# Graph attention on one core: the low pass of weights times V over the full array, between transposes

**Trace summary.** The page is one execution under the profiler, slowest core; times in us unless marked ns, Lnnn a source line. Parts: engine busy times, 40 slices in busy tenths (PEclk is TensorE's granted clock), DMA queues, the critical chain, the costliest instruction groups (busy, mean ns, idle before and its releaser), DMA issues.

```text
span 3196.2 us, 75817 instructions
## 1 busy us (share of the span) xinstructions
PE 3143.9 (98%) x21440; PEld 2498.0 (78%) x21440; DVE 2713.1 (85%) x6840; ACT 2514.4 (79%) x4665; POOL 1042.4 (33%) x1072
## 2 busy tenths in 40 slices
PE   8979999999999999999999999999999999999998
PEld 4438888888887888888888888888888888888886
DVE  3348888888888888888888888888888888888886
ACT  3338888888887888888888888888888888888887
POOL 0013332333233233323332333233233334433432
PEclk9989999999999999999999999999999999999999
DMA  9994323322354233233336322332237133223320
GB/s 286 326 313 151 120 83 128 128 109 94 128 158 173 115 131 128 78 122 130 122 106 219 128 103 100 128 128 91 109 140 237 72 129 128 98 102 131 125 74 19
DMA packets 143676, 430.82 MB, mean 135 GB/s; under 512 B 22304, under 2 KB 97056, under 8 KB 125728
## 3 DMA queue, kind: packets, MB, share of 16 engines
q1 hardware_dynamic: 132256, 392.75, 34.4%
q0 software_dynamic: 11392, 37.76, 3.4%
HBM read 359.14 MB, written 67.11 MB: 133 GB/s over the span
## 4 chain that ended last, share of the span: by engine, by line
PE 88%; DMA 2%; ACT 1%; issue 1%; DVE 1%; POOL 0%; SPq 0%; ACTq 0%; DVEq 0%; POOLq 0%
PE ps_t L621 31%; PE ps_oy L637 15%; PE ps_s L606 14%; PE ps_s L607 14%; PE ps_oy L643 10%; PE ps_oy L653 3%; DMA vb_sb<-vb_scr 2%; ACT high_w L692 1%; ACT L692 0%; DVE low_w L770 0%; DVE row L756 0%; ACT row L684 0%; POOL total L555 0%; SPq L493 0%; POOL total L544 0%
## 5 line engine op out<-in xcount | busy, mean ns | idle before, releaser
L756 DVE CUSTOM_DVE_ANT_0 row<-ps_s,mask 128x512 f32<-128x512 f32 x2048 | 1404.8, 686 | 304.9 <-PE ps_s L607 284.9
L692 ACT CAST high_w<-ps_t 128x512 fp32r<-128x512 f32 x2048 | 1186.7, 589 | 491.5 <-PE ps_t L621 490.6
L770 DVE TENSOR_TENSOR low_w<-ps_t,high_w 128x512 bf16<-128x512 f32 x2048 | 1406.2, 687 | 32.5 <-ACT high_w L692 29.7
L621 PE MATMUL ps_t<-ident,row 128*128 128x128 f32 x8192 | 1287.1, 280 | 1.2 <-ACT row L684 1.2
L684 ACT ACTIVATE row<-row,nmax 128x1024 f32<-128x1024 f32 x1024 | 1187.2, 1159 | 50.8 <-DVE nmax L764 50.8
L621 PEld LDWEIGHTS ps_t<-ident,row 128*128 128x128 f32 x8192 | 905.5, 140 | 205.6 <-issue 199.7
L606 PE MATMUL ps_s<-k_sb,q_hl 128*128 128x512 f32 x2048 | 979.5, 478 | 12.5 <-PEq L135 10.7
L637 PEld LDWEIGHTS ps_oy<-high_w,v_sb 128*128 128x128 f32 x4096 | 768.3, 188 | 172.9 <-issue 6.1
L113 POOL TENSOR_SCALAR mask<-stage 128x4096 bf16<-128x4096 f32 x128 | 461.3, 3604 | 1327.4 <-DVE ext L756 1326.6
L637 PE MATMUL ps_oy<-high_w,v_sb 128*128 128x256 f32 x4096 | 847.5, 289 | 4.7 <-DMA vb_sb<-vb_scr 4.7
L607 PE MATMUL ps_s<-k_sb,q_lh 128*128 128x512 f32 x2048 | 804.7, 393 | 0.0
(11 more groups left out here) (46 smaller groups left out, 1137.6 us busy)
## 6 DMA issues: line engine op xcount, KB each, us to landing
stage<-in_adj_dram SPq DMA_DIRECT2D x126, 2048.0 KB, 11.4
v_scr<-v_hl SPq DMA_DIRECT2D x32, 512.0 KB, 4.4
q_hl<-q_scr SPq DMA_DIRECT2D x256, 64.0 KB, 2.3
q_lh<-q_scr SPq DMA_DIRECT2D x256, 64.0 KB, 2.3
v_sb<-v_scr SPq DMA_DIRECT2D x8, 2048.0 KB, 10.8
y_scr<-total POOLq DMA_DIRECT2D x48, 256.0 KB, 2.6
k_sb<-k_scr SPq DMA_DIRECT2D x12, 1024.0 KB, 9.8
total<-y_scr POOLq DMA_DIRECT2D x48, 256.0 KB, 8.0
```

The lines of the kernel that those rows point to most:

```text
L621: last = nc.tensor.transpose(ps_t[t % T_RING][:, k, b * P:(b + 1) * P], row[h][b][:, (2 * j + k) * P:(2 * j + k + 1) * P], ident[:])
L692: nc.scalar.copy(high[t % TRING][:], ps_t[t % T_RING][:]).then_inc(high_done, 1)
L756: nc.vector.tensor_tensor_reduce(row[h][b][:, c * S_W:(c + 1) * S_W], ps_s[m % S_RING][:], mask[b][:, c * S_W:(c + 1) * S_W], 1.0, 3e38, A ...
L770: nc.vector.tensor_tensor(low[t % TRING][:], ps_t[t % T_RING][:], high[t % TRING][:].bitcast(F32), ALU.subtract).then_inc(low_done, 1)
```

**Timings so far.**

| what | value |
|---|---|
| median of the runs | 3196.14 us |
| span of the profiled execution | 3196.2 us |
| PE busy | 3143.9 us (98%) |
| DVE busy | 2713.1 us (85%) |
| ACT busy | 2514.4 us (79%) |
| POOL busy | 1042.4 us (33%) |
| chain that ended last | PE 88%, DMA 2%, ACT 1%, DVE 1% |
| mean of one weight load | 140 ns for a transpose (L621), 188 ns for the high part (L637), 108 ns for the low part (L643) |
| mask, one 128x4096 tile on POOL (L113) | 3604 ns, 128 of them |
| DMA share in the first 200 us | 0.96 to 1.00 |

**Computes.**

```python
adj = jnp.maximum(adj, jnp.eye(n))
keys    = jnp.einsum('nj,hjk->hnk', x, Wks)       # x: 4096 x 256
queries = jnp.einsum('nj,hjk->hnk', x, Wqs)
values  = jnp.einsum('nj,hjk->hnk', x, Wvs)
atts = jnp.einsum('hqk,hmk->hqm', queries, keys) / 64 ** 0.5
atts = softmax(atts - 1e16 * (1.0 - adj)[None, :, :], axis=-1)
y = jnp.einsum('hqm,hmk,hko->qo', atts, values, Wo)
out = layernorm(x + y, axis=-1)
```

**Patch.** V's bfloat16 copy becomes [V high, V low], 128 columns wide, so that the low pass is an ordinary matmul over the full array whose 128 outputs add to the same accumulator as the high pass. The two low matmuls of a step are placed between the transposes of that step. The order in a step is now: two score matmuls; transpose, low, transpose, low; transpose, transpose; two high matmuls. The projections make and store the second bfloat16 half with one more VectorE subtraction for each of 32 tiles. The adjacency rows are staged as half rows of 2048 in three buffers instead of two whole rows, GpSimd makes the mask in two halves of a row, and the diagonal is mended afterwards in the bfloat16 mask, with three small operations in place of five.

```diff
@@ attention, TensorE @@
-            def times_v(i, t):
+            def high_times_v(i, t):
...
                 for k in range(2):
                     nc.tensor.matmul(ps_oy[h][:, 0, :], v_sb[h][:, 2 * j + k, :], high[t % TRING][:, k, :],
                                      start=(j == 0 and k == 0), stop=False)
-                if j % 2 == 1:
+
+            def low_times_v(i, t, k):
+
+                h, j = t // STEPS, t % STEPS
+                if k == 0:
                     pe.wait_ge(low_done, RS * i + (t + 1))
-                    for u in (t - 1, t):
-                        for k in range(2):
-                            last = nc.tensor.matmul(ps_oy[h][k * DK:(k + 1) * DK, 0, :],
-                                                    vb_sb[h][:, 2 * (u % STEPS) + k, :], low[u % TRING][:, k, :],
-                                                    start=False, stop=(j == STEPS - 1 and u == t))
-                    last.then_inc(pv_done, 2)
+                last = nc.tensor.matmul(ps_oy[h][:, 0, :], vb_sb[h][:, 2 * j + k, :], low[t % TRING][:, k, :],
+                                        start=False, stop=(j == STEPS - 1 and k == 1))
+                if k == 1:
+                    last.then_inc(pv_done, 1)
...
             def steps(i, n, scoring=True):
                 for s in range(n):
-                    for part, lag in ((times_v, PV_LAG), (turn, LAG)):
-                        if s >= lag and scoring:
-                            part(i, s - lag)
-                        elif s < lag and due(i):
-                            part(i - 1, s - lag + RS)
                     if scoring:
                         scores(i, s)
+
+                    for k in range(2):
+                        lagged(turn, LAG, i, s, scoring, 0, k)
+                        lagged(low_times_v, PV_LAG, i, s, scoring, k)
+                    for b in range(QB):
+                        lagged(turn, LAG, i, s, scoring, 1, b)
+                    lagged(high_times_v, HIGH_LAG, i, s, scoring)
@@ lags (LAG = STEPS + 3) @@
+    HIGH_LAG = LAG + 2
     PV_LAG = LAG + 3
@@ projections, VectorE @@
                         nc.vector.tensor_tensor(v_hl[u][:, :, t, 1, :], heads(ps_v[t % 2]),
-                                                v_hl[u][:, :, t, 0, :].bitcast(F32), ALU.subtract).then_inc(v_low, 1)
+                                                v_hl[u][:, :, t, 0, :].bitcast(F32), ALU.subtract)
+                        nc.vector.tensor_tensor(v_bf[u][:, :, t, 1, :], heads(ps_v[t % 2]),
+                                                v_bf[u][:, :, t, 0, :], ALU.subtract).then_inc(v_low, 1)
@@ make_mask, GpSimd @@
+    for k in range(HALVES):
+        pool.wait_ge(sh.adj_in[b][k], 16 * n + 16)
+        if k == 0 and due(n):
+
+            pool.wait_ge(sh.masked, 2 * QB * S_ROW * (n - 1) + (QB + b + 1) * S_ROW)
+        pool.sem_inc(sh.pool_held, 1)
+        nc.gpsimd.tensor_scalar(sh.mask[b][:, k * half:(k + 1) * half], stage_of(sh, b, k)[:], -1.0, -BIG,
+                                ALU.add, ALU.mult).then_inc(sh.half_made, 1)
+    diag = sh.mask[b][:, bass.ds(g * QB * P + b * P, P)]
...
+    nc.gpsimd.tensor_tensor(sh.over[:], diag, sh.ident[:], ALU.mult).then_inc(sh.diag_done, 1)
...
+    nc.gpsimd.tensor_scalar(sh.over[:], sh.over[:], 0.0, None, ALU.max).then_inc(sh.diag_done, 1)
...
+    nc.gpsimd.tensor_tensor(diag, diag, sh.over[:], ALU.subtract).then_inc(sh.mask_ready, 1)
@@ attention, loads @@
+                sp.wait_ge(half_made, HALVES * QB * (i + 1))
+                for b, k in ((0, 0), (0, 1), (1, 0)):
+                    load_adj(sp, sh, adj_rows, g, b, k)
...
+                    if h == 0:
+
+                        sp.wait_ge(half_made, HALVES * QB * (i + 1) + 1)
+                        load_adj(sp, sh, adj_rows, g, 1, 1)
```

More of the change, by code:

```diff
@@ L37 @@
 QB = 2
-DIAG = 5
+HALVES = 2
+DIAG = 2
 def due(n):
@@ L57, in __init__ @@
         self.ident = sb("ident", [P, P])
-        self.off_diag = sb("off_diag", [P, P])
-        self.own = sb("own", [P, P])
-        self.kept = sb("kept", [P, P])
+        self.over = sb("over", [P, P], BF16)
         self.k_sb = [sb(f"k_sb{h}", [P, N], F32R) for h in range(2)]
@@ L63, in __init__ @@
         self.q_lh = [sb(f"q_lh{h}", [P, G], F32R) for h in range(2)]
-        self.stage = [sb(f"stage{b}", [P, N]) for b in range(QB)]
+        self.stage = [sb(f"stage{k}", [P, N // HALVES]) for k in range(3)]
         self.mask = [sb(f"mask{b}", [P, N], BF16) for b in range(QB)]
         self.qk_in = [sem(f"qk_in{h}") for h in range(2)]
-        self.adj0_in = [sem(f"adj0_in{b}") for b in range(QB)]
-        self.adj_in = [sem(f"adj_in{b}") for b in range(QB)]
+        self.adj_in = [[sem(f"adj_in{b}{k}") for k in range(HALVES)] for b in range(QB)]
+        self.half_made = sem("half_made")
         self.diag_done = sem("diag_done")
@@ L84, in load_q, with stage_of @@
         sp.dma_start(sh.q_lh[h][half, :].bitcast(F32), src[1 - s]).then_inc(sh.qk_in[h], 16)
-def make_mask(nc, pool, sh, n, g, b):
[L89 to L95, removed]
-    done = DIAG * (QB * n + b)
-    nc.gpsimd.tensor_copy(sh.own[:], diag).then_inc(sh.diag_done, 1)
-    nc.gpsimd.tensor_tensor(sh.kept[:], diag, sh.off_diag[:], ALU.mult).then_inc(sh.diag_done, 1)
+def stage_of(sh, b, k):
+    return sh.stage[(HALVES * b + k) % 3]
@@ new lines, in load_adj @@
+def load_adj(sp, sh, adj_rows, g, b, k):
+    half = sh.stage[0].shape[1]
+    sp.dma_start(stage_of(sh, b, k)[:], adj_rows[g, b, :, k * half:(k + 1) * half]).then_inc(sh.adj_in[b][k], 16)
+def make_mask(nc, pool, sh, n, g, b):
+    half = sh.stage[0].shape[1]
+    S_ROW = HALVES * half // BANK
+    for k in range(HALVES):
[6 more added lines that the diff above has]
+    diag = sh.mask[b][:, bass.ds(g * QB * P + b * P, P)]
+    done = DIAG * (QB * n + b)
+    pool.wait_ge(sh.half_made, HALVES * (QB * n + b + 1))
+    pool.sem_inc(sh.pool_held, 1)
+    nc.gpsimd.tensor_tensor(sh.over[:], diag, sh.ident[:], ALU.mult).then_inc(sh.diag_done, 1)
+    pool.wait_ge(sh.diag_done, done + 1)
+    pool.sem_inc(sh.pool_held, 1)
+    nc.gpsimd.tensor_scalar(sh.over[:], sh.over[:], 0.0, None, ALU.max).then_inc(sh.diag_done, 1)
@@ L149, in projections @@
         v_hl = [sb(f"v_hl{u}", [P, H, CB, 2, DK], F32R) for u in range(2)]
-        v_bf = [sb(f"v_bf{u}", [P, H, CB, DK], BF16) for u in range(2)]
+        v_bf = [sb(f"v_bf{u}", [P, H, CB, 2, DK], BF16) for u in range(2)]
         ps_x = [ctx.enter_context(nc.psum_tensor(f"ps_x{c}", [P, BANK], F32)) for c in range(CD)]
@@ L192, in _ @@
                     pool.dma_start(xin[u][:], xd[2 * r + u]).then_inc(x_in[u], 16)
-            nc.gpsimd.tensor_scalar(sh.off_diag[:], ident[:], -1.0, 1.0, ALU.mult, ALU.add).then_inc(ident_done, 1)
-            pool.wait_ge(ident_done, 2)
             for b in range(QB):
@@ L206, in _ @@
             v_blocks = v_scr.rearrange("h p b k -> b p h k")
+            adj_rows = adj.rearrange("(g b p) n -> g b p n", b=QB, p=P)
             def store(t, part, n, src):
@@ L221, in chunk @@
                 n = 2 * r + u
-                for b in range(QB):
-                    sp.dma_start(sh.stage[b][:, bass.ts(n, BANK)],
-                                 adj[b * P:(b + 1) * P, bass.ts(n, BANK)]).then_inc(sh.adj0_in[b], 16)
                 for kind, t in in_turn(TILES, CB):
@@ L238, in chunk @@
                 sp.dma_start(vb_scr[:, :, bass.ts(n, CB), :].rearrange("h p b k -> p h b k"),
-                             v_bf[u][:]).then_inc(v_stored[u], 16)
+                             v_bf[u][:].rearrange("p h b s k -> p h b (s k)")).then_inc(v_stored[u], 16)
             with sp.Fori(0, CHUNKS // 2 - 1) as r:
@@ L243, in _ @@
                 chunk(r, 1)
+            for b, k in ((0, 0), (0, 1), (1, 0)):
+                load_adj(sp, sh, adj_rows, 0, b, k)
             for s in range(RING):
@@ L250, in _ @@
                 chunk(CHUNKS // 2 - 1, u)
+            sp.wait_ge(sh.half_made, 1)
+            load_adj(sp, sh, adj_rows, 0, 1, 1)
             for u in range(2):
@@ L335, in chunk @@
                         nc.scalar.copy(v_hl[u][:, :, t, 0, :], heads(ps_v[t % 2]))
-                        nc.scalar.copy(v_bf[u][:, :, t, :], heads(ps_v[t % 2])).then_inc(v_high, 1)
+                        nc.scalar.copy(v_bf[u][:, :, t, 0, :], heads(ps_v[t % 2])).then_inc(v_high, 1)
                         continue
@@ L416, in attention @@
     NORMED = ROUNDS - GROUPS
-    ident, k_sb, q_hl, q_lh, stage, mask = sh.ident, sh.k_sb, sh.q_hl, sh.q_lh, sh.stage, sh.mask
-    qk_in, adj_in, mask_ready, masked = sh.qk_in, sh.adj_in, sh.mask_ready, sh.masked
+    ident, k_sb, q_hl, q_lh, mask = sh.ident, sh.k_sb, sh.q_hl, sh.q_lh, sh.mask
+    qk_in, half_made, mask_ready, masked = sh.qk_in, sh.half_made, sh.mask_ready, sh.masked
     with ExitStack() as ctx:
@@ L427, in attention @@
         v_sb = [sb(f"v_sb{h}", [P, N // P, 2 * DK], F32R) for h in range(2)]
```

(35 more changed lines are left out.)

**Estimate beforehand.** TensorE was taken to bound attention, busy 998 of 1000 us, with VectorE's 892 as floor. Saving 0.08 to 0.14 us over 2048 steps gave 165 to 290 us; 220 us was taken, so 2975 us, range 2890 to 3110 us.

**Effect.** New time over old: 1.0061, so slower.

The change makes the kernel slower: 3215.14 us (median of 4 runs, 3214.73 to 3216.51) against 3196.17 us, a ratio of 1.0061 with a 95% interval of 1.0047 to 1.0074. That is 19 us more, where 221 us less had been forecast.

A forecast was written before the change was run, and what follows sets the result against it.

The forecast's parts named there:

- a weight load probably holds each one up by 0.03 us: Attention step's transposes: 0.09 us each against 0.06 us at the high pass's pace; the load hides behind a low matmul.
- the 0.07 to 0.11 us a step that were to be hidden: Attention step: gain counted from hiding the transposes' weight loads behind the low matmuls placed between them.
- the switching: TensorE's low pass: price of changing to the narrow tiling and back, 0.15 us, part of which was to be saved.
- 1.14 + 0.24 = 1.38 us: Attention step: 1.14 us without a low pass, plus 0.24 us for two wide low matmuls in every step.
- by itself that gives back nothing: Wide low pass: two matmuls of 0.12 us add 0.24 us a step, against 0.245 us for the narrow ones.
- The rival that was named: Attention step: 0.15 us switching belongs to bfloat16 between float32 matmuls, paid twice; 1.68 us, about 3800 us; slower, chance 0.14.
- some new bubbles: Attention stage: new gaps expected with VectorE 95% busy or more; 220 us taken from a gain of 165 to 290.
- move little: Projections (one more VectorE operation, twice the bfloat16 bytes) and GpSimd's mask (busy 340 of 1000 us): little effect on time.

**Why the prediction was wrong.**

**What was forecast.** A step was to fall from 1.38 to 1.24-1.30 us and the kernel by 220 us to 2975 us. The step measured 1.354 us and the kernel took 3215.1 us, 19 us more than before. The first scores come 12.7 us later; rounds 2 to 47 give back 10.9 us in all; the rounds that also do the layer norm (49 to 62) cost 16.0 us.

**The step that failed: "a weight load probably holds each one up by 0.03 us. Behind a low matmul that load is hidden".** The forecast took 0.09 us for a transpose, from four of them starting 0.36 us before the scores. That start is not when the fourth transpose is done: in the kernel before the two score matmuls behind it took 0.54 us until the next instruction, in the kernel after, behind a high matmul, 0.46 us. The missing 0.08 us belonged to the last transpose. Each costs 109 ns, in both kernels, between low matmuls or between transposes. With the low pass moved back behind the transposes and all else as changed, the step took 1.358 us, against 1.354. So of the 0.07 to 0.11 us a step that were to be hidden, 0.004 us were. The sum had a slip besides: two low matmuls that hide 0.03 us each give 0.06 us, not 0.07 to 0.11; and the switching, which it takes off once more, is not in 1.14 + 0.24 = 1.38 us to begin with.

**What the wide low pass is worth.** The forecast put a wide low matmul at 0.12 us, "by itself that gives back nothing", and that was nearly right. It measures 109 ns, four in two steps 0.44 us, against 0.49 us for the narrow pass with its changes of tiling: that is the 0.03 us by which the step fell. It costs its columns: with 128 instead of 256 streamed it took 56 ns. The Trainium skill gives the spacing of matmuls, counted without weight loads, as their columns over 2.4 GHz plus 2.5 ns ("TensorE: Matmul & The Clock Gate", section "Back-to-back issue gap"). The 56 and 109 ns of the low matmuls agree with it, though each brings a weight load; the 109 ns of a transpose of 128 columns do not. For a stream in which every matmul has its load the same section states about 81 ns at 128 columns, and the 56 ns measured here are less. The changed kernel with the order of the kernel before inside a step took 3179.6 us, and with neither wide pass nor copy, the staging alone changed, 3192.8 us: the wide pass brings 13 us net, after the price of its copy at the start.

**The rival that was named did not come.** bfloat16 matmuls between float32 ones were to cost 0.15 us of switching each time. Low matmul to transpose and back is 109 ns either way, no more than between transposes. The switching before belonged to the narrow tiling: 0.33 us from the start of the high pass to that of the low one, where a high pass takes 0.24 us before transposes, and also before the wide low pass in the old order. The Trainium skill says that a change of tiling mode drains TensorE ("TensorEngine Tiling (Array Packing)", section "Key Properties"); the trace of before shows no drain as such but fits: the first narrow weight load starts only with its matmul (both at 1507.95 us), while the load for a transpose behind a high pass starts 0.1 us ahead of its matmul.

**The main cause of the slower time is the new order in a step, above all the interleaving, that is, the low matmuls between the transposes.** Putting the old order back, with the wide low pass kept, took the kernel from 3215.1 to 3179.6 us, 16.6 us below the kernel before. Of these 35.5 us, 28.7 are the interleaving: with only the low pass moved behind the transposes it took 3186.5 us. The two low matmuls make the last transpose of a step 0.22 us later. After an output projection ScalarE scales y, falls behind, and rounds the turned tiles late; VectorE idles up to 0.98 us for them, and the scores wait for VectorE. With ScalarE's y scaling cut short, interleaved and apart took the same 45.10 us a round (rounds without the layer norm), where they had taken 45.83 and 45.45. A step of the new order without waits is even shorter than one of the old order, 1.354 against 1.371 us; the waits, and the layer norm rounds above all, cost more than that gives. The forecast said that some new bubbles would appear with VectorE 95% busy. That was the right kind of loss, without a price of its own; but it looked for it in VectorE's load, and it lay in the latency through ScalarE.

**The layer norm rounds.** Rounds 49 to 61 take 47.77 us after against 46.63 before; with round 62 that is 16 us in all. It isn't the staging (46.63 us with it alone); with the old order back they take 46.27 us, with the low pass apart 47.16. So the order makes it, and the interleaving a part. The trace shows the same chain as behind a projection. The kernel after, in the second step of such a round:

```profile
2508.10 1.28 ACT L726 ACT_TABLE_LOAD   x1
...
2509.29 0.40 PE L614 MATMUL ps_s<-k_sb,q_hl 128*128 128x512 f32 x1
2509.39 0.30 ACT L726 ACTIVATE std<-mean_var,eps 128x2 f32<-128x2 f32 x1
...
2509.60 0.56 ACT L706 CAST high_w<-ps_t 128x512 fp32r<-128x512 f32 x1
...
2510.18 1.28 ACT L706 ACT_TABLE_LOAD   x1
...
2510.19 0.69 DVE L784 TENSOR_TENSOR low_w<-ps_t,high_w 128x512 bf16<-128x512 f32 x1 [1.22 <-ACT high_w L706]
...
2511.80 0.50 PE L614 MATMUL ps_s<-k_sb,q_hl 128*128 128x512 f32 x1 [0.99 <-DVE ext L770]
```

ScalarE needs the square root for the deviation and loads an activation table before it and after it, 1.28 us each. It rounds late, VectorE stands idle 1.22 us, and the scores come 2.51 us after the last ones instead of 1.354. The kernel before loads the same two tables, but its scores wait far less. From 2500 to 3100 us the waits view has, after:

```profile
PEld ps_s L614 <- DVE ext L770: 29.0, 70, 1.2
PE ps_s L614 <- DVE ext L770: 12.2, 13, 1.0
```

and before:

```profile
PEld ps_s L606 <- DVE ext L756: 5.5, 26, 0.3
```

With the old order back and the wide low pass kept it is 2.8 us. No run took the table loads away, so what they cost is not shown apart from the order.

**The start.** The forecast that the projections "move little" was wrong by 12.7 us: the first scores come at 226.5 instead of 213.8 us. The DMA engines are full there (share 0.96 to 1.00), so the 4.19 MB more of V's copy are on the path, 13.7 us at 306 GB/s. VectorE's extra subtraction alone moved nothing (215.1 us against 215.2), and the staging 1.4 us. A run that stored half of the copy did not confirm the bytes directly, since it also cut the packets; the cause rests on the trace and on having ruled out the other two.

**The staging and the mask** were rightly judged to move little. Alone they took the kernel 4 us down, where a new pair of heads begins.

**What to carry to other kernels.**

Read an instruction's price from the start of one to the start of the same point a period later, and check that the neighbours did not take over a part of it: a group that seems fast may hand its tail to the next one. Where one engine's results feed a chain through two others back to it, the place of an instruction inside the period is worth as much as its length; before putting work between the producers of a tile, ask who takes the tile and whether that engine is ever late. And bytes that are free where the DMA has room are on the path in a stage where it is full.

**What the runs showed of the hardware.**

A float32 transpose of 128 columns takes TensorE 109 ns from start to start, as long as a bfloat16 matmul of 256 columns (109 ns) and twice one of 128 columns (56 ns). It takes that between other transposes, behind a bfloat16 matmul and before one, and 115 to 117 ns behind a low matmul of 128 columns. Whether its weight load or its own streaming sets this was not separated.

The trace puts a part of an instruction's time on the one behind it. A score or high matmul that follows a run of transposes is shown to start only 28 ns behind the last one, and the missing 81 ns stand in its own spacing: 314 instead of 233 ns from the first score matmul to the second, 202 instead of 117 ns from the first high matmul to the second. This is no price of the change from one kind to the other, for it follows the length of what went before. Behind the output projection, whose matmuls take 215 ns each, it is again 28 ns, and 420 instead of 233 ns to the second score matmul, so 187 ns are missing: 28 and 187 make 215. Behind two bfloat16 matmuls of 109 ns each (the kernel whose low pass stands behind the transposes) it is 28 and 201 ns, as behind transposes.
